# Clearing an accumulator by a ScalarE copy of zeros in place of a GpSimd memset

**Trace summary.** One profiled execution on the slowest core, in us unless ns is written; L12 is line 12 of the kernel. 1 busy time (PEld: TensorE's weight loads), 2 busy tenths in 40 slices (PEclk: granted clock), 3 DMA queues, 4 the chain that ended last, 5 costly groups with the idle time before them and its releaser, 6 DMA issues. The chain is left out here.

```text
span 3183.1 us, 46615 instructions
## 1 busy us (share of the span) xinstructions
PE 2072.2 (65%) x12432; PEld 1746.6 (55%) x12433; DVE 1939.3 (61%) x5386; ACT 860.7 (27%) x2271; POOL 1767.1 (56%) x1823
## 2 busy tenths in 40 slices
PE   3775666666666666666666666665342999999990
PEld 2454444444444444444454444444242999999990
DVE  6545666666666666666666666666784665656655
ACT  1222222222221122222222111221342555554540
POOL 1006777777777777777777777775375221212110
PEclk7997888888878788888878888877555999999995
DMA  1333444444444444444444444443544222212118
GB/s 44 113 110 101 109 108 108 109 108 108 109 108 109 108 108 109 108 108 109 108 109 109 108 109 108 108 109 82 154 143 118 68 79 63 85 57 73 42 43 241
DMA packets 194804, 327.35 MB, mean 103 GB/s; under 512 B 71775, under 2 KB 127182, under 8 KB 194780
## 3 DMA queue, kind: packets, MB, share of 16 engines
q0 software_dynamic: 97872, 254.29, 29.5%
q1 hardware_dynamic: 74328, 51.16, 5.8%
q10 hardware_dynamic: 22580, 21.64, 2.2%
HBM read 278.03 MB, written 47.99 MB: 102 GB/s over the span
## 5 line engine op out<-in xcount | busy, mean ns | idle before, releaser
L625 POOL DMA_INDIRECT rows<-proj_table,idx x1568 | 1483.7, 946 | 710.0 <-issue 417.8
L670 PE MATMUL banks<-weighed,onehot 128*128 128x264 f32 x3136 | 1082.4, 505 | 737.8 <-DVE weighed L741 737.0
L670 PEld LDWEIGHTS banks<-weighed,onehot 128*128 128x128 f32 x3136 | 735.0, 246 | 910.7 <-issue 764.9
L845 ACT ACTIVATE banks<-score,neg_bound 128x32 f32<-128x32 f32 x392 | 114.1, 291 | 1570.3 <-DVE score L734 1570.3
L731 DVE TENSOR_TENSOR raw_score<-rows,target 128x32 f32<-128x32 f32 x392 | 75.3, 192 | 714.1 <-DMA rows<-proj_table,idx 714.1
L741 DVE TENSOR_TENSOR weighed<-rows,banks 128x1024 f32<-128x1024 f32 x392 | 474.8, 1211 | 0.0
L1466 POOL DMA_INDIRECT results_by_token<-yrow,goes_to x104 | 108.1, 1039 | 483.6 <-DVE yrow L1426 345.3
L707 DVE TENSOR_TENSOR onehot<-banks,key_tab 128x512 f32<-128x512 f32 x397 | 270.9, 683 | 0.0
L1364 ACT ACTIVATE hid<-banks,params 128x256 f32<-128x256 f32 x416 | 197.8, 477 | 269.6 <-PE banks L1319 263.4
L1414 DVE TENSOR_TENSOR hidl<-hid,hidh 128x256 fp32r<-128x256 f32 x416 | 170.0, 425 | 149.8 <-ACT hidh L1358 149.7
L1319 PE MATMUL banks<-f_xth,w1h 128*128 128x256 f32 x832 | 236.5, 284 | 26.4 <-ACT hid L1364 15.6
(11 more groups left out here) (235 smaller groups left out, 2873.6 us busy)
## 6 DMA issues: line engine op xcount, KB each, us to landing
rows<-proj_table,idx POOLq DMA_INDIRECT x1568
w_raw<-in_L_ffn_W_dram POOLq DMA_DIRECT2D x14, 1024.0 KB, 6.7
xrow<-tokens_by_expert SPq DMA_DIRECT2D x106, 128.5 KB, 2.1
c_y<-results_by_token SPq DMA_DIRECT2D x10, 1120.0 KB
proj_table<-trow ACTq DMA_DIRECT2D x50, 128.9 KB
xin<-in_x_dram SPq DMA_DIRECT2D x50, 125.0 KB
skip_rows<-srow ACTq DMA_DIRECT2D x50, 125.0 KB
r_skin<-skip_rows SPq DMA_DIRECT2D x10, 625.0 KB
```

Of the source, the lines that this page charges most:

```text
L625: nc.gpsimd.indirect_dma_start(rows[k][:, i, :], None, table, bass.IndirectOffsetOnAxis(ap=idx[pair][:, col:col + 1], axis=0)).then_inc(ga ...
L670: mm = nc.tensor.matmul(acc_bank[u // 2 % 2][:, 0:ROW], onehot[u][:, i, :], weighed[:, k * SET + i, :], start=(u % 2 == 0 and i == 0), sto ...
```

**Starting point.**

| | before |
|---|---|
| median of 3 runs | 3184.22 us |
| lowest and highest run | 3181.36 and 3184.82 us |
| span of the profiled execution | 3183.1 us |
| busy: PE, DVE, ACT, POOL | 65%, 61%, 27%, 56% of the span |
| end of the first block's last table write on DVE | 47.95 us after the start |
| GpSimd's memset of `acc` | 11.53 us, from 1.96 us on |

**Computes.**

```python
proj = (x @ Wp.T).reshape(-1, H, FO)                       # x: layernorm of the input
s = leaky_relu(scores_src[src] + scores_trg[trg], 0.2)
exp_s = exp(s - max(s))
denom = segment_sum(exp_s, trg, N)
out = segment_sum(proj[src] * (exp_s / denom[trg])[:, :, None], trg, N)
x = x_in + elu(out + x @ Wskip.T + bias)
# then, for each node: top 2 of 8 experts, LayerNorm, Linear 256->1024, GELU, Linear 1024->256,
# summed by the router's weights and added to x
```

**Change tried.** The memset of `acc` on GpSimd is gone. ScalarE, after its four copies of source numbers and the short copy behind them, copies a row of zeros (`zero16`, 264 bf16 a partition, written by VectorE) over all 52 rows of `acc`, with the row repeated by a stride of zero. A new semaphore, `zeroed`, tells ScalarE that `zero16` is written; it joins the list of those that the next block clears.

```diff
-        dve_step, pe_step = sem("range_dve"), sem("range_pe")
-        m["spent"] = [iota_done, consts, loaded, pe_input, turned, dst_out, src_out, dve_step, pe_step]
+        dve_step, pe_step, zeroed = sem("range_dve"), sem("range_pe"), sem("zeroed")
+        m["spent"] = [iota_done, consts, loaded, pe_input, turned, dst_out, src_out, dve_step, pe_step, zeroed]
...
         @block.gpsimd
...
-            nc.gpsimd.memset(m["acc"][:], 0.0)
...
         @block.vector
...
-            nc.vector.memset(m["zero16"][:], 0.0)
+            nc.vector.memset(m["zero16"][:], 0.0).then_inc(zeroed, 1)
...
         @block.scalar
...
             act.wait_ge(src_out, EC)
+            act.wait_ge(zeroed, 1)
             nc.scalar.copy(m["src_tab"][:, STEPS * G:STEPS * G + ROUND * SET], m["src_tab"][:, 0:ROUND * SET])
+            nc.scalar.copy(m["acc"][:], m["zero16"][0:NP, :].unsqueeze(1).to_broadcast([NP, NT + 2, ROW]))
```

**Effect.** The kernel needs nearly the same time, 0.13% less.

| | before | after |
|---|---|---|
| median of 20 runs | 3182.6 us | 3179.14 us |
| lowest and highest run | 3179.79 and 3184.82 us | 3176.28 and 3180.68 us |
| span of the profiled execution | 3183.1 us | 3178.1 us |
| end of the first block's last table write on DVE | 47.95 us | 44.44 us |

The kernel is faster by a ratio of 0.9987, with a 95% interval of 0.9981 to 0.9993. The medians differ by 3.46 us; the prediction stood on the first three runs of before, whose median was 3184.22 us.

A forecast was written before the change was run, and what follows sets the result against it. The prediction took VectorE's chain, its head held by GpSimd's memset, to set the first block's end: 3184.2 - 4.5 (earlier cast) + 0.1 (semaphore) is about 3179.8 us, range 3176 to 3183, with 0.80 for within 0.2%.

The forecast's parts named there:

- The main cause: First block, head of VectorE's chain: GpSimd's accumulator memset keeps VectorE out, so the 128x128 tensor_scalar shows 11.21 us.
- The size of the hold on the path: First block, VectorE: without the memset the cast of edge numbers starts at 9.3 us instead of 13.8, gaining 4.5 us.
- That all behind the cast moves up with it: First block: everything following the cast on VectorE and TensorE moves up by the same 4.5 us.
- What is added lies off the path: First block, ScalarE: clearing 13728 accumulator elements takes 15 us, to 33 us, while VectorE works until about 43.5 us.
- The rival, a slow widening copy that ends the block later: ScalarE's repeated-row copy at 3 ns an element ends at 59 us, kernel 3195 us; chance of over 0.2% slower 0.04.
- The semaphore: Next block: one more semaphore to clear takes back at most 0.1 us.

**Why the prediction was right, and which terms were off.**

**What the prediction said.** A chain on VectorE sets the end of the first block, GpSimd's memset of the accumulator holds the head of that chain, and the block ends 4.5 us earlier without it, less 0.1 us for one more semaphore: 3179.8 us, a real gain of under 0.2%. The median fell from 3182.6 to 3179.14 us, a ratio of 0.9987 (0.9981 to 0.9993), or 3.46 us.

**The main cause.** The memset on GpSimd kept VectorE from its next fast operation until it ended. The 128x128 tensor_scalar that took 11.21 us beside the memset took 0.28 us without it, and the cast of the edge numbers, which has to wait for that constant and for the loads, started at 9.97 us in place of 13.82 us. The last table write ended 3.51 us earlier, at 44.44 us. The median fell by 3.46 us, but its interval reaches from 2.2 to 6.0 us (0.0007 to 0.0019 of 3182.6 us), so that the two agree to 0.05 us is in part chance. That it is the memset was shown by moving it: put behind the constants, it left these at 0.28 us and stretched the cast from 1.23 to 6.09 us; put behind the copies of source numbers, it stretched a 0.43 us copy to 7.26 us; cut to half, it held the constant for 5.49 us but let the cast start at 9.90 us. Against the kernel before, the first block ended 0.72 us later, 2.94 us later and 3.74 us earlier in these three, and the median moved the same way: 1.45 us up, 2.42 us up and 3.65 us down.

Not every VectorE operation is held. Those that were have one tensor as input and both ends in SBUF, the on-chip buffer of the kernel's tiles, and the cast is fast: 2048 elements in 1.23 us, where a reduction of as many takes 2.27 us and passed. VectorE's two memsets at 2.12 and 2.26 us, which fall into the GpSimd memset, took 0.17 us each with it and without it.

This is what the Trainium skill, page "SBUF — State Buffer", section "Who interferes with whom", states: VectorE and GpSimd share one pair of SBUF ports, as an exclusive lock for the whole instruction; `copy`, `cast` and `tensor_scalar` can take it, `tensor_reduce` on trn2 never contends, and ScalarE has ports of its own. The traces agree on who is held and for how long: tensor_scalar, cast and copy were held to the memset's end, three reductions beside the memset kept their 2.27, 1.74 and 0.69 us, and ScalarE's 11.63 us copy of the same cells held nothing. That the hold is one of ports is the page's explanation; no row shows a port.

**The size of the hold on the path: mis-sized.** The prediction put the start of the freed cast at 9.3 us. It took the bytes to end near 8.5 us and allowed 0.8 us more. In finer stretches the DMA engines after the change were still 0.21 busy from 8.6 to 8.8 us and 0.05 from 8.8 to 9.0 us, so the bytes ended near 8.9 us, and the cast started about 1.1 us behind that, at 9.97 us. The term was 3.85 us, not 4.5 us. The rest of the hold lay in the shadow of the loads and was worth nothing: without the memset VectorE waits 6.86 us for them in its place. The run with half of the clear left on GpSimd agrees, with a constant held to 7.84 us and a cast at 9.90 us.

**That all behind the cast moves up with it: not quite.** Of the 3.85 us the end of the block kept 3.51. The transposes on TensorE behind the casts took longer: from the first of them to `real` it was 18.45 - 11.34 = 7.11 us, against 21.72 - 15.18 = 6.54 us before. Some 0.25 us came back in the 16 matmuls of the ends, 3.53 us against 3.78 us: their granted clock was 0.50 (1.2 GHz) throughout before, and after the change it rose during the last of them, to 1.00 (2.4 GHz) from 27.5 us on.

**What is added lies off the path: right, with a wrong rate.** The copy was put at 15 us by the rate of a 512-element ScalarE cast out of PSUM. It started at 19.22 us instead of about 18 us, took 11.63 us, 0.85 ns an element, and ended 13.6 us ahead of VectorE. With the memset kept and the copy done as well, the kernel took 3184.15 us beside 3184.43 us for the kernel before, a ratio of 1.0001 (0.9992 to 1.0010). A copy of half the cells took 5.91 us, so each further element cost (11.63 - 5.91) / 6864 = 0.83 ns. The Trainium skill, page "ScalarE: Activation LUTs", section "Step-by-step: what each stage is for", states 0.833 ns an element whatever the function; these two rows agree with it, so the widening read of a repeated row costs nothing more.

**The rival, a slow widening copy that ends the block later,** with the kernel at 3195 us, needed 3 ns an element and fell by the 0.85 ns an element that the copy took.

**The semaphore.** From the last table write to SyncE's first load of the next block it was 48.96 - 47.95 = 1.01 us before and 45.51 - 44.44 = 1.07 us after: 0.06 us, within the 0.1 us given. In the four variants, which all have the added semaphore, it was 1.07 us too.

**The time itself: in part luck.** The forecast of 3179.8 us lies 0.7 us from the measured 3179.14 us, because two errors partly cancel: it started from a median of three runs, 3184.22 us, that lay 1.62 us above that of 20, and its gain of 4.4 us was 0.94 us too large.

**What to carry to other kernels.**

Where a short VectorE operation shows many times its usual duration and ends just behind a GpSimd instruction (here 0.08 to 1.08 us behind it), suspect that it is held: look for the GpSimd row that overlaps it, not at its own size. What freeing it is worth is not the length of the hold but how far it reaches past the next wait of the chain; here 3.85 us, with a constant that showed 11.21 us. A clear that nobody needs soon goes to an engine that holds nobody (ScalarE's 11.63 us were free), or is cut so that it ends inside a wait that is there anyway.

**What the runs showed that was not expected.**

GpSimd and ScalarE clear at the same rate: 11.53 and 11.63 us for the same 13728 elements a partition, 5.81 and 5.91 us for half of them. The move gained nothing in the speed of the clear.

The same transposes did not take the same time in each profile. The timeline before, each row of TensorE with x4 four transposes, x16 the matmuls of the ends, and the row of VectorE its first operation behind the transposes:

```profile
15.18 1.09 PE L300 MATMUL banks<-ident,dst_rows 128*128 128x128 f32 x4 [15.18 <-DVE dst_rows L224]
...
18.84 0.98 PE L300 MATMUL banks<-ident,dst_rows 128*128 128x128 f32 x4
19.65 0.60 PE L300 MATMUL banks<-ident,src_rows 128*128 128x128 f32 x4
...
21.72 0.67 DVE L233 SCALAR_TENSOR_TENSOR real<-dst_rows 128x512 f32<-128x512 f32 x1
...
27.47 3.78 PE L306 MATMUL banks<-ident,ends 128*128 128x128 f32 x16 [6.34 <-DVE ends L240]
```

and after:

```profile
11.34 1.09 PE L299 MATMUL banks<-ident,dst_rows 128*128 128x128 f32 x4 [11.34 <-DVE dst_rows L223]
...
15.85 1.06 PE L299 MATMUL banks<-ident,src_rows 128*128 128x128 f32 x4
16.71 0.80 PE L299 MATMUL banks<-ident,dst_rows 128*128 128x128 f32 x4
17.34 0.60 PE L299 MATMUL banks<-ident,src_rows 128*128 128x128 f32 x4
...
24.22 3.53 PE L305 MATMUL banks<-ident,ends 128*128 128x128 f32 x16 [6.27 <-DVE ends L239]
```

The step from about 1.06 to 0.60 us a group came between 3.7 and 4.5 us after the first transpose before, and between 5.4 and 6.0 us after it with the change; with the memset kept and the copy added, the fast groups began after 3.7 us. Over all kernels, the step began 3.7 us after the first transpose in the three that started transposing at 15 us or later, and 4.5 to 5.4 us after it in the three that started near 11 us, so part of the loss may belong to the earlier start. The granted clock reads 1.00, its level of 2.4 GHz, over these stretches in both, so its rows do not explain the step. Yet the slow groups come every 0.86 us, 0.21 us a transpose, and that is also the step of the matmuls of the ends before (starts at 28.06, 28.28 and 28.49 us), where the granted clock reads 0.50, its level of 1.2 GHz; the fast groups come every 0.44 us. So the slow transposes keep the pace of the lower level, and whether the reading of 1.00 holds for them is not shown. What sets the moment of the step stays open; it moved the end of the block by some tenths of a microsecond.

Single profiles scatter by more than this change's parts: between the two profiles the first write of the accumulator in the edge loop moved by 258.6 - 256.1 = 2.5 us and the end of the span by 5.0 us, though nothing in those stages was changed. Only the median of 20 runs comes back to the 3.5 us of the first block.
